# The last 28 chunks of a 5x5 convolution, computed by even and odd columns

**Profile.** The page is one execution under the profiler, slowest core; times in us unless marked ns, Lnnn a source line. Parts: engine busy times, 40 slices in busy tenths (PEclk is TensorE's granted clock), DMA queues, the critical chain, the costliest instruction groups (busy, mean ns, idle before and its releaser), DMA issues.

```text
span 1847.8 us, 25289 instructions
## 1 busy us (share of the span) xinstructions
PE 1696.5 (92%) x8352; PEld 866.1 (47%) x8352; DVE 1362.4 (74%) x1979; ACT 1303.9 (71%) x1814; POOL 1298.9 (70%) x1120
## 2 busy tenths in 40 slices
PE   2989989978886699999999999999999999999998
PEld 1434434444444355455555555555555544444443
DVE  7687777888888999778789999778789844433121
ACT  1578888877777799777778899677778962234442
POOL 1577777767777788887877788787777883335663
PEclk8999999989998899999999999999999999999999
DMA  3122222367762336677753337677732269963432
GB/s 115 35 84 88 94 89 92 109 238 260 267 223 96 98 109 204 239 258 257 247 177 120 116 126 241 232 268 257 247 105 98 98 219 344 347 211 123 128 111 85
DMA packets 225490, 316.58 MB, mean 171 GB/s; under 512 B 17776, under 2 KB 159312, under 8 KB 225360
## 3 DMA queue, kind: packets, MB, share of 16 engines
q1 hardware_dynamic: 225360, 314.96, 50.2%
HBM read 179.77 MB, written 134.74 MB: 170 GB/s over the span
## 4 chain that ended last, share of the span: by engine, by line
PE 69%; DVE 14%; ACT 8%; issue 7%; POOL 2%; DMA 0%; ACTq 0%; SPq 0%; DVEq 0%
PE psum L990 31%; PE psum L935 12%; PE psum L946 12%; PE psum L969 10%; ACT L494 2%; DVE trf L727 2%; DVE pol L750 2%; ACT Z L469 2%; DVE Z L721 1%; PE psum L957 1%; DVE bst L566 1%; ACT sq L483 1%; DVE sq L739 1%; ACT trf L495 1%; PE psum L972 1%
## 5 line engine op out<-in xcount | busy, mean ns | idle before, releaser
L990 PE MATMUL psum<-conv_in,convw 128*128 128x512 f16 x2880 | 644.2, 380 | 9.1 <-DVE outs L773 6.0
L990 PEld LDWEIGHTS psum<-conv_in,convw 128*128 128x128 f16 x2880 | 278.1, 97 | 369.7 <-issue 38.6
L946 PE MATMUL psum<-Grow,split 128*128 128x512 f16 x1536 | 368.2, 391 | 31.9 <-DVE Z L721 24.4
L353 POOL TENSOR_TENSOR conv_in<-x1t,conv_in 128x520 f16<-128x520 f32 x192 | 239.8, 1278 | 82.5 <-ACT conv_in L507 82.5
L969 PE MATMUL psum<-Gcol,Z 128*128 128x254 f16 (+1 forms) x2208 | 277.5, 273 | 3.5 <-issue 3.2
L513 ACT ACTIVATE outs<-psum,gn 128x512 f32<-128x512 f32 x128 | 99.1, 774 | 252.0 <-PE psum L990 185.3
L935 PE MATMUL psum<-arena,mixw 128*128 128x512 f32 x512 | 248.3, 614 | 24.2 <-issue 24.2
L373 POOL TENSOR_TENSOR sq<-sq,pol 128x512 f32<-128x512 f32 x128 | 169.9, 1327 | 142.9 <-ACT sq L490 142.8
L946 PEld LDWEIGHTS psum<-Grow,split 128*128 128x128 f16 x1536 | 152.1, 103 | 217.6 <-issue 58.4
L969 PEld LDWEIGHTS psum<-Gcol,Z 128*128 128x128 f16 x2208 | 214.9, 98 | 68.5 <-issue 36.0
L483 ACT ACTIVATE sq<-trf 128x512 f32<-128x512 f32 x256 | 146.9, 622 | 133.3 <-DVE trf L734 78.3
(11 more groups left out here) (160 smaller groups left out, 2526.7 us busy)
## 6 DMA issues: line engine op xcount, KB each, us to landing
pol_dram<-pol SPq DMA_DIRECT2D x128, 512.0 KB, 2.9
arena<-pol_dram SPq DMA_DIRECT2D x128, 512.0 KB, 5.5
x1t<-x_dram SPq DMA_DIRECT2D x64, 640.0 KB, 4.7
raw<-x SPq DMA_DIRECT2D x64, 512.0 KB, 4.3
arena<-x SPq DMA_DIRECT2D x128, 256.0 KB, 5.3
x_dram<-arena SPq DMA_DIRECT2D x256, 128.0 KB, 2.7
out<-outs SPq DMA_DIRECT2D x256, 128.0 KB, 2.4
Zmid<-Z SPq DMA_DIRECT2D x184, 2.0 KB
```

Source lines behind the costliest of these rows:

```text
L353: ins = G.tensor_tensor(conv_in[:, k % 2, 1, rows], x1t[:, k % 2, rows], conv_in[:, k % 2, 0, rows], ALU.subtract)
L946: ins = T.matmul(psum[:, f, :], split[:, k, xt, f, c, kb, :], Grow[:, gt, kb].rearrange("p i r -> p (i r)"), start=(kb, xt, gt) == terms[0 ...
L990: ins = T.matmul(psum[:, 5 + n, :], convw[:, b % 2, wt, (0, 2, 1)[n], kx, :], conv_in[:, k % 2, xt, blocks, 4 - kx:4 - kx + W], start=(kx, ...
```

**Timings so far.**

- time, median of 3 runs: 1849.35 us (1849.34 to 1850.13)
- profiled execution, its own time: 1849.57 us
- its span: 1847.8 us
- granted TensorE clock, mean: 0.972
- PE (TensorE) busy: 1696.5 us, 92%
- DVE (VectorE) busy: 1362.4 us, 74%
- ACT (ScalarE) busy: 1303.9 us, 71%
- POOL (GpSimd) busy: 1298.9 us, 70%
- share of the 16 DMA engines, main queue: 50.2%

**Computes.**

```
# x: (4, 32, 256, 256) f32; alpha, w: the fractional Fourier layer; weight: (32, 32, 5, 5)
def _L0_conv_ref(x, alpha, w):
    Y = _frft2d(x.astype(complex64), alpha, alpha)      # along rows and columns
    out = concatenate([abs(Y), angle(Y) / PI], axis=1)
    return einsum('oc,bchw->bohw', w, out)

def _L1_conv_ref(x, weight):                            # 5x5 convolution by FFT
    xp = pad(x, 2 on each side, mode='reflect')
    ...
    return out[:, :, p:-p, p:-p]

x = x + _L0_conv_ref(_gn(x), alpha, w)                  # _gn: group norm, 16 groups
x = x + _L1_conv_ref(_gn(x), weight)
return x
```

**Modification.** From chunk 36 on, each row of the input is split into odd and even columns, and two new rows of differences between them are made. Each of the three sums of a chunk then has three parts over 256 columns (128 columns of each of two row blocks): differences with taps 4, 2, 0 (9 matmuls), other differences with taps 3, 1 (6 matmuls), and the shared columns with sums of taps (9 matmuls): 72 matmuls of 256 columns a chunk. ScalarE writes the split rows with their pads, VectorE makes the column differences and the row differences, ScalarE the high parts and GpSimd the low parts. Normalisation and differences come one step sooner than before. ScalarE copies the shared sum out of PSUM, and VectorE makes the output rows in five operations of 512 elements in place of two. The sums of taps are made once for each of the last two images.

```
+    FAST = 36
+    HW, FW = WP // 2, 3 * (WP // 2) - 1
+    PITCH = FW + HW
...
+        raw_flat = raw[:, :, :, :, :].rearrange("p s c k w -> p (s c k w)")
+        fastx = [raw_flat[:, at:at + 6 * PITCH].rearrange("p (k n) -> p k n", k=6) for at in (0, 6 * PITCH - HW)]
+        fast_odd = split[:, :, :, :, :, :, :].rearrange("p a t f c k w -> p (a t f c k w)")[:, 0:24 * (HW - 1)]\
+            .rearrange("p (s t k n) -> p s t k n", s=2, t=2, k=6)
+        shared = fold[:, :, 0].rearrange("p a c k w -> p a (c k w)")
...
+                if k - 2 >= FAST:
+                    sp.wait_ge(S["xc_n"], k - 1)
+                else:
+                    wait(sp, "xc_lo", k - 1)
...
+            def fast_lo(k):
+                pool.wait_ge(S["xc_hi"], k + 1)
+                G.tensor_tensor(conv_in[:, k % 2, 1], fastx[k % 2][:, :, 0:WP], conv_in[:, k % 2, 0], ALU.subtract)\
+                    .then_inc(S["xc_lo"], 1)
+                pool.wait_ge(S["fx_hi"], k - FAST + 1)
+                G.tensor_tensor(fast_odd[:, k % 2, 1], fastx[k % 2][:, :, WP:FW], fast_odd[:, k % 2, 0], ALU.subtract)\
+                    .then_inc(S["fx_lo"], 1)
+            def sum_taps(b):
+                pool.wait_ge(S["ws_raw"], b - (B - 3))
+                G.tensor_tensor(tap_sums(b), convw_raw[:, :, 2:KT:2, :], convw_raw[:, :, 1:KT:2, :], ALU.add).then_inc(S["ws_sum"], 1)
...
+            def normalise_fast(k):
+                b, buf, f = k // NCHUNK, x1t[:, k % 2, 0:CB], fastx[k % 2][:, 0:CB]
+                bias, scale = gn2[:, b % 2, 12:13], gn2[:, b % 2, 11:12]
+                act.wait_ge(S[f"xc_in{k % 2}"], loads(k, 2))
+                act.wait_ge(S["gn2_done"], b + 1)
+                act.wait_ge(S["fold_done"], NPAIRS - WIDE // 2)
+                act.wait_ge(S["ws_ready"], 1)
+                wait(act, "fx_lo", k - FAST - 1)
+                A.activation(f[:, :, 0:W // 2], buf[:, :, 1:1 + W:2], ACT.Identity, bias=bias, scale=scale)
+                A.activation(f[:, :, FW + 1:FW + 1 + W // 2], buf[:, :, 2:2 + W:2], ACT.Identity, bias=bias, scale=scale)
+                A.activation(f[:, :, HW - 2:HW], buf[:, :, W - 1:2:4 - W], ACT.Identity, bias=bias, scale=scale)
+                A.activation(f[:, :, FW:PITCH:HW - 1], buf[:, :, 2:W - 1:W - 4], ACT.Identity, bias=bias, scale=scale)\
+                    .then_inc(S["xc_n"], 1)
+            def fast_hi(k):
+                act.wait_ge(S["fx_dif"], k - FAST + 1)
+                act.wait_ge(S["s1_mm"], NCH)
+                act.wait_ge(S["cv_mm"], 3 * k - 3)
+                A.copy(conv_in[:, k % 2, 0], fastx[k % 2][:, :, 0:WP]).then_inc(S["xc_hi"], 1)
+                A.copy(fast_odd[:, k % 2, 0], fastx[k % 2][:, :, WP:FW]).then_inc(S["fx_hi"], 1)
+            def shared_out(k):
+                b = k // NCHUNK
+                act.wait_ge(S["cv_mm"], 3 * k + 1)
+                wait(act, "cv_free", 2 * k - 2)
+                A.activation(shared[:, k % 2], psum[:, 6, :], ACT.Identity, bias=gn2[:, b % 2, 8:9], scale=gn2[:, b % 2, 9:10])\
+                    .then_inc(S["fx_mid"], 1)
...
+            def fast_columns(k):
+                f, n = fastx[k % 2], k - FAST + 1
+                odd_columns, even = f[:, 0:CB, 0:HW], f[:, 0:CB, FW:PITCH]
+                dve.wait_ge(S["xc_n"], k + 1)
+                V.tensor_tensor(f[:, 0:CB, HW:WP], even, odd_columns, ALU.subtract)
+                V.tensor_tensor(f[:, 0:CB, WP:FW], even[:, :, 1:HW], odd_columns[:, :, 0:HW - 1], ALU.subtract).then_inc(S["fx_col"], 1)
+                dve.wait_ge(S["fx_col"], n)
+                V.tensor_tensor(f[:, 5, 0:FW], f[:, 2, 0:FW], f[:, 3, 0:FW], ALU.subtract).then_inc(S["fx_extra"], 1)
+                V.tensor_tensor(f[:, 0, 0:FW], f[:, 0, 0:FW], f[:, 1, 0:FW], ALU.subtract)
+                dve.wait_ge(S["fx_extra"], n)
+                V.tensor_tensor(f[:, 2:5:2, 0:FW], f[:, 2:5:2, 0:FW], f[:, 1:4:2, 0:FW], ALU.subtract).then_inc(S["fx_dif"], 1)
...
+            def fast_shared(k):
+                b, n = k // NCHUNK, k - FAST + 1
+                dve.wait_ge(S["fx_mid"], n)
+                both = shared[:, k % 2].rearrange("p (c n) -> p c n", c=2)
+                V.scalar_tensor_tensor(both, psum[:, 1:2, 0:W].to_broadcast([P, 2, W]), gn2[:, b % 2, 9:10], both,
+                                       ALU.mult, ALU.add).then_inc(S["fx_both"], 1)
+            def fast_rows(k, h):
+                b, n = k // NCHUNK, k - FAST + 1
+                dve.wait_ge(S["cv_mm"], 3 * k + 2 + h)
+                dve.wait_ge(S["fx_both"], n)
+                dve.wait_ge(S[f"cv_out{h}"], 32 * k)
+                to = outs[:, h].rearrange("p j (i c) -> p c j i", c=2)
+                own = psum[:, 5 + 2 * h, :].rearrange("p (c j i) -> p c j i", c=2, j=2)
+                half = psum[:, 2 + h:3 + h, 0:W].rearrange("p o (j i) -> p o j i", j=2).to_broadcast([P, 2, 2, W // 2])
+                V.scalar_tensor_tensor(to, own, gn2[:, b % 2, 9:10], shared[:, k % 2].rearrange("p (c j i) -> p c j i", c=2, j=2),
+                                       ALU.mult, ALU.add).then_inc(S["fx_side"], 1)
+                dve.wait_ge(S["fx_side"], 2 * n - 1 + h)
+                V.scalar_tensor_tensor(to, half, gn2[:, b % 2, 9:10], to, ALU.mult, ALU.add).then_inc(S["cv_free"], 1)
...
+            def sum_weights(b):
+                g, to = gn2[:, b % 2], conv_sums(b)
+                dve.wait_ge(S["ws_sum"], b - (B - 3))
+                V.tensor_scalar(to[:, 0], tap_sums(b), g[:, 14:15], None, ALU.mult).then_inc(S["ws_hi"], 1)
+                dve.wait_ge(S["ws_hi"], b - (B - 3))
+                V.scalar_tensor_tensor(to[:, 1], tap_sums(b), g[:, 14:15], to[:, 0], ALU.mult, ALU.subtract).then_inc(S["ws_ready"], 1)
...
+            def fast_part(k, j):
+                b, f = k // NCHUNK, k - FAST
+                if f == 0 and j == 0:
+                    pe.wait_ge(S["z_lo"], NCH)
+                    pe.wait_ge(S["y_free"], NCH)
+                parts = [(n, c) for n in (1, 0, 2) for c in (0, 2, 1)]
+                for n, c in parts[:4] if j == 0 else parts[4:]:
+                    if n == 1:
+                        pe.wait_ge(S["cv_free"], 2 * k) if f == 0 else pe.wait_ge(S["fx_mid"], f)
+                        wait(pe, "fx_both", f)
+                    else:
+                        pe.wait_ge(S["cv_part"], 2 * FAST)
+                        pe.wait_ge(S["cv_free"], 2 * k - 1 + n // 2)
+                    if c == 2:
+                        pe.wait_ge(S["ws_ready"], b - (B - 3))
+                    if c == 1:
+                        pe.wait_ge(S["fx_lo"], f + 1)
+                    x, taps = (
+                        (conv_in[:, k % 2, :, :, HW:WP], ((0, (4,)), (1, (2,)), (2, (0,)))),
+                        (fast_odd[:, k % 2], ((0, (3,)), (1, (1,)))),
+                        (conv_in[:, k % 2, :, :, 0:HW], ((0, (4, 3)), (1, (2, 1)), (2, (0,)))))[c]
+                    dst = psum[:, (2, 1, 3)[n], 0:W] if c == 2 else psum[:, 5 + n, W * c:W * c + W]
+                    blocks, r = (slice(0, 6, 5), slice(1, 4, 2), slice(2, 5, 2))[n], (0, 2, 1)[n]
+                    terms = [(sh, kx, xt, wt) for sh, kx in taps for xt, wt in ((0, 0), (1, 0), (0, 1))]
+                    for sh, kx, xt, wt in terms:
+                        w = convw[:, b % 2, wt, r, kx[0], :] if len(kx) == 1 else conv_sums(b)[:, wt, r, kx[0] // 4, :]
+                        ins = T.matmul(dst, w, x[:, xt, blocks, sh:sh + W // 2],
+                                       start=(sh, kx, xt, wt) == terms[0], stop=(sh, kx, xt, wt) == terms[-1])
+                    if c == 1:
+                        ins.then_inc(S["cv_mm"], 1)
...
+                if k >= FAST:
+                    return fast_part(k, j)
...
-                if chunk_at(n, 2) is not None:
+                if chunk_at(n, 2) is not None and chunk_at(n, 2) < FAST:
                     chunk_differences(chunk_at(n, 2))
                 if chunk_at(n, 1) is not None:
-                    chunk_lo(chunk_at(n, 1))
+                    (fast_lo if chunk_at(n, 1) >= FAST else chunk_lo)(chunk_at(n, 1))
...
+                    (fast_hi if chunk_at(n, 2) >= FAST else chunk_hi)(chunk_at(n, 2))
                 if chunk_at(n, -1) is not None:
-                    rows_out(chunk_at(n, -1), 0)
-                if chunk_at(n, 3) is not None:
+                    if chunk_at(n, -1) >= FAST:
+                        shared_out(chunk_at(n, -1))
+                    else:
+                        rows_out(chunk_at(n, -1), 0)
+                if chunk_at(n, 3) is not None and chunk_at(n, 3) < FAST:
                     normalise_x1(chunk_at(n, 3))
+                if (chunk_at(n, 4) or 0) >= FAST:
+                    normalise_fast(chunk_at(n, 4))
...
-                    add_middle(chunk_at(n, -2))
+                    if chunk_at(n, -2) >= FAST:
+                        fast_rows(chunk_at(n, -2), 1)
+                    else:
+                        add_middle(chunk_at(n, -2))
...
```

(57 more changed lines are left out.)

**Forecast.** The prediction took TensorE to bound the kernel's last third. Gains of 8 us among the last mixes and 39 us in the other twenty chunks, less 6 us for late weights, took 41 us off 1849.35: 1808 us, range 1796 to 1827.

**After the run.** Slower: a run takes 0.87% more time than it did.

| | before | after |
|---|---|---|
| time, median | 1849.69 us (1849.34 to 1850.13, 4 runs) | 1865.20 us (1861.49 to 1871.49, 4 runs) |
| span of the profiled execution | 1847.8 us | 1859.6 us |
| PE busy | 1696.5 us | 1655.1 us |
| DVE busy | 1362.4 us | 1547.5 us |
| ACT busy | 1303.9 us | 1332.0 us |

The ratio is 1.0087, with a 95% interval of 1.0059 to 1.0116: slower. TensorE lost 41 us of busy time, VectorE gained 185 us, and the kernel became 15.5 us longer.

The account below looks back on a forecast made before the run.

Parts of the forecast that it names:

- the late weights: Late normalisation's weights, built by two more steps on VectorE before chunk 48: 6 us subtracted from the gain.
- A chunk costs 7.8 us on TensorE: From chunk 36 on, 72 passes of 256 columns at 108 ns each: 7.8 us a chunk, 1.9 us less.
- VectorE's new work is 7.9 us a chunk: Columns and differences at most 4.2 us plus five output operations 3.7 us: upper bound 7.9 us, against TensorE's 7.8 us.
- a few tenths: VectorE's new load, close to TensorE's new pace, may take a few tenths of a microsecond of each chunk's gain.
- Transfers let through only 8 us of the gain among the last mixes: Eight chunks among the last mixes, DMA already at a share of 0.99: 1 us gained for each, 8 us in all.
- 5.4 MB a chunk: Data moved per chunk among the last mixes, taking 15.7 us at 343 GB/s, where one chunk took 16.6 us.
- No cost ahead of chunk 36: The forecast sum had terms only for the 28 chunks from 36 on and the late weights, none for earlier work.
- The strongest way to a slower kernel: Casts waiting for TensorE, GpSimd's 5.3 us and queues in series: over 10 us a chunk, near 1864 us; slower, chance 0.04.

**Why the prediction was wrong.**

The change computes the last 28 chunks of the convolution with 72 matmuls of 256 columns in place of 45 of 512. 1808 us were forecast (1796 to 1827), 41 us less than before; measured were 1865.2 us, 15.5 us more than before, 1.0087 times before (1.0059 to 1.0116). In the profiled executions the kernel is 11.8 us longer.

**The main cause.** The new preparation on VectorE, ScalarE and GpSimd became slower than TensorE. VectorE's first difference of a chunk reads two inputs from SBUF, starts 0.05 us behind the start of GpSimd's second low part and ends 0.70 us behind its end (1748.77 and 1748.07 us): 2.24 us in place of 0.83. And by the order of ScalarE's queue (casts of a chunk, then normalisation of the next) the differences form a closed loop with ScalarE: 4.97 us of differences, then 4.64 us of casts and normalisation. The loop takes 9.61 us a chunk, against 9.75 us for TensorE before and 7.93 us that it now needs. With GpSimd's low parts nearly all left out the pace was 8.6 us and the kernel took 1839.4 us; with ScalarE's order changed as well, 7.93 us and 1830.4 us, with TensorE 100% busy. With the order changed alone, GpSimd working, it was 10.7 us and 1887.4 us. So the waits and the loop account for 35 of the 57 us between the forecast and the result (1865.2 to 1830.4). Of the rest, in the profiled execution of the 1830.4 us kernel (20.5 us under the kernel before, where 41 were forecast), the late weights are 9 us, the stretch ahead of the mixes 6 us, the mixes 3 us, and the steady chunks, which gained 27 of 29 us, 2 us.

The wait is plainest in the statistics of the last image, one-element operations on VectorE. The timeline of the changed kernel:

```profile
1660.85 2.29 DVE L911 TENSOR_TENSOR gn<-gn 128x1 f32<-128x1 f32 x1
1663.17 1.52 DVE L912 TENSOR_TENSOR gn<-gn 128x1 f32<-128x1 f32 x1
...
1660.07 3.06 POOL L382 TENSOR_TENSOR conv_in<-raw,conv_in 128x1560 f16<-128x1560 f32 x1 [7.14 <-ACT conv_in L567]
1663.08 1.60 POOL L385 TENSOR_TENSOR split<-raw,split 128x774 f16<-128x774 f32 x1
```

And with GpSimd's low parts left out:

```profile
1661.79 0.19 DVE L911 TENSOR_TENSOR gn<-gn 128x1 f32<-128x1 f32 x1
1662.01 0.16 DVE L912 TENSOR_TENSOR gn<-gn 128x1 f32<-128x1 f32 x1
```

One element took 2.29 us, to 1663.14, where GpSimd's operation ended at 1663.13; the next took 1.52 us, to 1664.69, where GpSimd's next ended at 1664.68. Without them they took 0.19 and 0.16 us. VectorE's output operations, each with one of its inputs in PSUM, stay at 0.74 and 0.75 us beside GpSimd's low parts of the steady chunks: two of them (from 1753.66 and 1754.45 us) run wholly inside the low part from 1753.07 to 1756.13 us. Of the five differences of a steady chunk only the first met a low part; the other four took 0.56 to 0.97 us. What decides which operations wait is not shown.

Point by point:

- *A chunk costs 7.8 us on TensorE, 108 ns a matmul.* Nearly exact: 110 ns and 7.93 us, once nothing held it back. It did not set the pace.
- *VectorE's new work is 7.9 us a chunk "as an upper bound".* This is the step that failed. The operations by themselves are less, 3.7 us of differences and 3.7 us of output. But a bound from one row's 947 ns for 640 elements held no wait for GpSimd, which cost 1.4 us a chunk and brought VectorE's busy time to 8.5 us. And busy time was the wrong question: the loop with ScalarE (4.97 and 4.64 us) exceeded TensorE's time while VectorE was busy for 89% of it. The prediction let VectorE take "a few tenths" of each gain; the loop took 1.7 of 1.8 us. From chunk 49 on 5.5 us were gained where 15 chunks at 1.94 us were expected to give 29.
- *6 us for the late weights.* Far too small. Chunks 44 to 48 took 64.4 us against 49.2 before. In them are the steady loop, the lengthened one-element chain (2.29, 1.52, 2.37 and 1.52 us for four of its steps), and a TensorE stall of 9.63 us while VectorE built the weights. With the last image's sums of taps left out the stall was 5.48 us; with the sums built and GpSimd's low parts left out it was 5.65 us, and the five chunks took 54.6 us. The two are not to be added: beside a low part the first operation of the sums took 3.33 us, and without it 0.60 us. Behind the 9.63 us stall TensorE's granted clock was 0.50, and its next 24 matmuls took 4.37 us, where the 24 behind them took 2.64 us at a granted clock of 1.00: 1.7 us more, which the prediction did not have.
- *Transfers let through only 8 us of the gain among the last mixes.* Right in kind; 5.6 us of it arrived. The terms of its 5.4 MB a chunk as listed (4, 0.64 and 0.5) add up to 5.1 MB, 15.0 us at 343 GB/s in place of 15.7. The DMA engines were at a share of 0.94 to 1.02, and TensorE waited for the loads of magnitude and angle, once for 2.18 us. With GpSimd's low parts left out the same stretch took 123 to 125 us, against 122.6 with them and 128.2 before: the preparation did not hold it.
- *No cost ahead of chunk 36.* Missed: the first mix of the last image came 7.7 us late. TensorE's wait at the third image's weights, where the first sums of taps are built, grew from 3.5 to 6.7 us; most of the rest are waits for VectorE just ahead of chunk 36 (1.59 and 3.05 us). With GpSimd's low parts left out 6.0 us of it remained. No run took the rest apart; that the new order, which begins with the middle sum, loses the cover it had for the release of that bank is read from the code and the 3.05 us wait for the last of the old output additions, and was not tested.
- *The strongest way to a slower kernel: casts, low parts and queues in series to over 10 us, near 1864 us.* The time came out so, the mechanism only in part. The series was a different one: TensorE's end and GpSimd's operations are not links of the loop; GpSimd acts on it through VectorE's first difference, which takes 2.24 us in place of 0.83 beside it. Its two operations took 4.64 us and not 5.3. So the nearness of 1864 to 1865.2 us is luck. A slower kernel had been given a chance of 0.04.

Set against the forecast, in the profiled executions: 24 us from chunk 49 on, 19 us in chunks 44 to 48, 8 us ahead of the mixes and 2 us among them make up the 53 us between 41 less and 12 more.

**What to carry to other kernels.**

When a change takes time off the busiest engine and puts work on the others, add up the closed loop of their queues (who waits for whom from chunk k to chunk k+1, in program order), not each engine's busy time: here VectorE was only 89% busy, and a loop of 9.61 us left 0.14 of the 1.8 us a chunk that TensorE could have saved. Price VectorE operations like the differences here at their own time plus what is left of a GpSimd operation beside them (the first one, 0.83 us alone, took 2.24 us where 1.54 us of GpSimd's operation were left, and 3.08 us where 2.38 us were left), and see which of them an order change moves next to it: a queue order that was better by 0.7 us without GpSimd's work was worse by 1.1 us with it. A serial chain of one-element operations was dear there: four took 7.7 us, and 0.7 us with GpSimd's low parts left out.

**What the hardware showed beyond what was expected.**

- VectorE's wait for GpSimd showed as a longer operation, not as idle time: 0.83 us became 2.24 or 3.08 us, one element 2.29 us. A group's mean hides it (L844 took 0.82 to 2.27 us in the 28 chunks of the changed kernel); lengths of one shape in different places show it.
- An operation that reads one tensor from SBUF was longer beside GpSimd too: the TENSOR_SCALAR of 768 elements that begins the sums of taps took 3.33 us beside GpSimd's low part and 0.60 us without. A RECIPROCAL of one element beside the same kind of GpSimd work stayed at 0.15 us.
- GpSimd's operations became longer beside VectorE's as well: its low part of 774 elements took 1.61 us at the median of the changed kernel's 28 chunks. With the normalisation ahead of the casts it took 2.20 us where it started at 1804.93, while VectorE's first difference (1802.59 to 1805.67) was still running.
- ScalarE's normalisation into split rows cost 0.98 us for each of two strided halves of 640 elements and 0.40 us for each of two pad operations of 10 elements, where one operation of 1,280 elements took 1.45 us before.
- The changed kernel's time was less steady than that of before: 1861.49 to 1871.49 us in four runs, against 1847.33 to 1852.36 us in eleven later runs of the kernel before. Its two longest runs had the lowest mean granted clocks (0.962 and 0.959, against 0.968 and 0.970). No run looked for the reason.
